# Stacking the high and low embedding rows in one product, and one value unit ahead of a tile's transposes

## What was changed

The 39 embedding rows are laid out twice on the partitions, at 0 to 38 and at 64 to 102, with zero rows between them, and the selection of one image (37 columns) beside them, in one array of 103 x 293 that comes in one transfer instead of two. ScalarE repeats the selection for 16 images when it copies it. VectorE rounds all 103 rows to their high part, and in the lower copy puts the low part in its place. One product of 103 rows then adds both parts. The first value unit stands ahead of the transposes of the fourth tile instead of behind them.

```diff
-        emb_sb = sb("emb_sb", [EMB_ROWS, D], f32)
-        sel_sb = sb("sel_sb", [EMB_ROWS, TOKENS], f32)
-        sel_r = sb("sel_r", [EMB_ROWS, TOKENS], f32r, ...)
-        emb_hi = sb("emb_hi", [EMB_ROWS, D], f32r, ...)
-        emb_lo = sb("emb_lo", [EMB_ROWS, D], f32r, ...)
+        emb_sb = sb("emb_sb", [ALL_ROWS, D + SEQ], f32)     # ALL_ROWS = 64 + 39
+        sel_r = sb("sel_r", [ALL_ROWS, TOKENS], f32r, ...)
+        emb_parts = sb("emb_parts", [ALL_ROWS, D], f32r, ...)
...
             act.dma_start(emb_sb[:, :], emb).then_inc(emb_in, 16)
-            act.dma_start(sel_sb[:, :], emb_sel).then_inc(emb_in, 16)
...
-            act.wait_ge(emb_in, 32)
-            act.activation(sel_r[:, :], sel_sb[:, :], ACT.Copy).then_inc(sel_ready, 1)
+            act.wait_ge(emb_in, 16)
+            act.activation(sel_r[:, :].rearrange("p (i s) -> p i s", i=IMAGES),
+                           emb_sb[:, D:D + SEQ].unsqueeze(1).to_broadcast([ALL_ROWS, IMAGES, SEQ]), ACT.Copy).then_inc(sel_ready, 1)
...
-            dve.wait_ge(emb_in, 32)
-            dve.tensor_copy(emb_hi[:, :], emb_sb[:, :]).then_inc(emb_hi_ready, 1)
+            dve.wait_ge(emb_in, 16)
+            dve.tensor_copy(emb_parts[:, :], emb_sb[:, 0:D]).then_inc(emb_hi_ready, 1)
             dve.wait_ge(emb_hi_ready, 1)
-            dve.tensor_tensor(emb_lo[:, :], emb_sb[:, :], emb_hi[:, :].bitcast(f32), ALU.subtract).then_inc(emb_ready, 1)
+            dve.tensor_tensor(emb_parts[LOW_ROWS:ALL_ROWS, :], emb_sb[LOW_ROWS:ALL_ROWS, 0:D],
+                              emb_parts[LOW_ROWS:ALL_ROWS, :].bitcast(f32), ALU.subtract).then_inc(emb_ready, 1)
...
             def add_rows(t):
                 s, n = TILES[t]
                 dst = bank[EMBED_BANKS[t]][0:n, 0:D]
-                mm(dst, sel_r[:, s:s + n], emb_hi[:, :], start=False, stop=False)
-                mm(dst, sel_r[:, s:s + n], emb_lo[:, :], start=False, stop=True).then_inc(patch_mm, 1)
+                mm(dst, sel_r[:, s:s + n], emb_parts[:, :], start=False, stop=True).then_inc(patch_mm, 1)
...
-            transpose_ln(NT - 2)
-
             pe.wait_ge(h_ready, len(V_BANKS))
             project_v(0)
+            transpose_ln(NT - 2)
             project_v(1)
             transpose_ln(NT - 1)
```

More of the change, by code:

```diff
@@ L22 @@
 EMB_ROWS = SEQ + 2
+LOW_ROWS = 64
+ALL_ROWS = LOW_ROWS + EMB_ROWS
 TILES = [(s, min(128, TOKENS - s)) for s in range(0, TOKENS, 128)]
@@ L42, with build @@
 PARTS = 2 * EXPERTS + 2
-def build(nc, patches, wT, emb, emb_sel, consts, wq, wk, wv, bqk, bv, wo, bo, rw, rb, w1, b1, w2, b2, sums, out):
+def build(nc, patches, wT, emb, consts, wq, wk, wv, bqk, bv, wo, bo, rw, rb, w1, b1, w2, b2, sums, out):
     f32, f32r, bf16, u32 = mybir.dt.float32, mybir.dt.float32r, mybir.dt.bfloat16, mybir.dt.uint32
@@ L135, in build @@
         maskR = sb("maskR", [128, 4, W3], bf16)
-        emb_sb = sb("emb_sb", [EMB_ROWS, D], f32)
-        sel_sb = sb("sel_sb", [EMB_ROWS, TOKENS], f32)
-        sel_r = sb("sel_r", [EMB_ROWS, TOKENS], f32r, r_e + 4 * 2 * 1024)
-        emb_hi = sb("emb_hi", [EMB_ROWS, D], f32r, r_e + 4 * (2 * 1024 + TOKENS))
-        emb_lo = sb("emb_lo", [EMB_ROWS, D], f32r, r_e + 4 * (2 * 1024 + TOKENS + D))
+        emb_sb = sb("emb_sb", [ALL_ROWS, D + SEQ], f32)
+        sel_r = sb("sel_r", [ALL_ROWS, TOKENS], f32r, r_e + 4 * 2 * 1024)
+        emb_parts = sb("emb_parts", [ALL_ROWS, D], f32r, r_e + 4 * (2 * 1024 + TOKENS))
         bqk_sb = sb("bqk_sb", [128, 2, PAIRS], f32)
@@ L1402, in constants @@
             c[row, C_MR:C_MR + W3][mine] = 0.0
-    sel = np.zeros((EMB_ROWS, IMAGES, SEQ), np.float32)
+    sel = np.zeros((EMB_ROWS, SEQ), np.float32)
     for i in range(SEQ):
-        sel[i, :, i] = 1.0
-        sel[SEQ if i else SEQ + 1, :, i] = 1.0
-    return c, sel.reshape(EMB_ROWS, TOKENS)
+        sel[i, i] = 1.0
+        sel[SEQ if i else SEQ + 1, i] = 1.0
+    return c, sel
 def kernel(x, L0_tok_W, L0_tok_b, L0_tok_class_token, L0_tok_pos_embedding, L0_attn_Wq, L0_attn_bq, L0_attn_Wk,
@@ L1423 @@
     consts, sel = constants()
+    emb = np.zeros((ALL_ROWS, D + SEQ), np.float32)
+    for first_row in (0, LOW_ROWS):
+        emb[first_row:first_row + SEQ, 0:D] = np.asarray(L0_tok_pos_embedding)[0]
+        emb[first_row + SEQ, 0:D] = np.asarray(L0_tok_b)
+        emb[first_row + SEQ + 1, 0:D] = np.asarray(L0_tok_class_token)[0, 0]
+        emb[first_row:first_row + EMB_ROWS, D:] = sel
     arrays = {
@@ L1426 @@
         "wT": np.asarray(L0_tok_W).T.reshape(PC, 128, D).transpose(1, 0, 2),
-        "emb": np.concatenate([np.asarray(L0_tok_pos_embedding)[0], np.asarray(L0_tok_b)[None],
-                               np.asarray(L0_tok_class_token)[0]]),
-        "emb_sel": sel, "consts": consts,
+        "emb": emb, "consts": consts,
         "wq": L0_attn_Wq, "wk": L0_attn_Wk, "wv": L0_attn_Wv,
```

## The computation

```python
proj = jnp.einsum('bnk,dk->bnd', patches, W) + b
cls = jnp.broadcast_to(class_token, (B, 1, proj.shape[-1]))
out = jnp.concatenate([cls, proj], axis=1) + pos_embedding
...
V = (x @ Wv + bv).reshape(B, N, N_HEAD, V_DIM)      # x = _layernorm(out)
```

## Baseline

| what | value |
|---|---|
| time, median of 3 runs | 189.84 us (189.79 to 189.96) |
| the profiled execution | 190.04 us, its span 188.2 us |
| TensorE busy | 181.1 us, 96% of the span |
| VectorE busy | 115.3 us (61%) |
| ScalarE busy | 111.0 us (59%) |
| GpSimd busy | 83.5 us (44%) |
| mean granted TensorE clock | 0.994 of full speed |

### Its profile

The page is one execution under the profiler, slowest core; times in us unless marked ns, Lnnn a source line. Parts: engine busy times, 40 slices in busy tenths (PEclk is TensorE's granted clock), DMA queues, the critical chain, the costliest instruction groups (busy, mean ns, idle before and its releaser), DMA issues.

```text
span 188.2 us, 4236 instructions
## 1 busy us (share of the span) xinstructions
PE 181.1 (96%) x1569; PEld 163.7 (87%) x1569; DVE 115.3 (61%) x278; ACT 111.0 (59%) x382; POOL 83.5 (44%) x79
## 2 busy tenths in 40 slices
PE   7899999999999999998899999999999999999991
PEld 2588887899988888987799999999899999999991
DVE  0745664600266777788847778887457556655653
ACT  3155885166487766668859342675947665865700
POOL 1038859498023333335541034223315758394600
PEclk9999999999999999999999999999999999999997
DMA  5999917756500000029210048899019899321324
GB/s 180 361 408 414 354 26 212 165 138 260 186 5 0 0 3 0 5 51 386 81 73 26 0 158 290 288 388 349 2 22 347 253 340 373 75 28 17 72 78 129
DMA packets 18203, 30.79 MB, mean 164 GB/s; under 512 B 1630, under 2 KB 13621, under 8 KB 18091
## 3 DMA queue, kind: packets, MB, share of 16 engines
q1 hardware_dynamic: 16848, 28.77, 45.3%
q0 software_dynamic: 672, 0.59, 2.4%
q10 hardware_dynamic: 664, 1.18, 1.8%
HBM read 26.31 MB, written 1.80 MB: 149 GB/s over the span
## 4 chain that ended last, share of the span: by engine, by line
PE 79%; ACT 8%; DVE 5%; DMA 4%; issue 1%; DVEq 0%; SPq 0%; ACTq 0%
PE bank L1327 15%; PE bank L1343 12%; PE bank L1061 12%; PE bank L1163 8%; ACT e_sb L536 7%; PE bank L1035 7%; PE bank L1206 4%; DMA patches_sb<-patches 4%; PE bank L1143 3%; PE bank L1126 2%; DVE neg_max L742 2%; PE bank L1018 2%; PE bank L984 2%; PE bank L1114 1%; PE bank L1354 1%; PE bank L990 1%
## 5 line engine op out<-in xcount | busy, mean ns | idle before, releaser
L536 ACT ACTIVATE e_sb<-bank,neg_max 111x111 f32<-111x111 f32 (+1 forms) x96 | 31.7, 354 | 13.3 <-DVE neg_max L742 13.3
L392 POOL TENSOR_TENSOR e_sb<-e_sb,row_inv 111x444 f32<-111x444 f32 (+1 forms) x24 | 20.1, 845 | 35.9 <-DVE row_inv L761 35.9
L1327 PE MATMUL bank<-xe_sb,w 128*128 128x93 f32 x256 | 29.8, 275 | 0.2 <-issue 0.2
L1327 PEld LDWEIGHTS bank<-xe_sb,w 128*128 128x128 f32 x256 | 29.2, 192 | 0.5 <-issue 0.4
L424 POOL TENSOR_TENSOR w_lo<-w,w_hi 128x1024 fp32r<-128x1024 f32 x8 | 21.3, 2666 | 9.3 <-ACT w_hi L599 5.9
L599 ACT ACTIVATE w_hi<-w 128x1024 fp32r<-128x1024 f32 x16 | 16.0, 1050 | 9.7 <-PE bank L1343 9.7
L1061 PE MATMUL bank<-lnT_hi,w_hi 128*128 128x296 f32 x64 | 20.7, 324 | 0.2 <-DVE kT_sb L775 0.2
L536 ACT ACTIVATION_READ_ACCUMULATOR e_sb<-bank,neg_max 111x1 f32 (+1 forms) x96 | 20.8, 217 | 0.0
L640 ACT ACTIVATE bank<-bank,b_sb 128x93 f32<-128x93 f32 x64 | 15.8, 313 | 6.0 <-PE bank L1327 6.0
L1061 PE MATMUL bank<-lnT_hi,wqk_lo 128*128 128x296 f32 x64 | 19.2, 299 | 0.0
L1061 PE MATMUL bank<-lnT_lo,w_hi 128*128 128x296 f32 x64 | 19.0, 298 | 0.0
(11 more groups left out here) (161 smaller groups left out, 455.1 us busy)
## 6 DMA issues: line engine op xcount, KB each, us to landing
w<-w SPq DMA_DIRECT2D x16, 1024.0 KB, 7.4
patches_sb<-patches SPq DMA_DIRECT2D x4, 384.0 KB, 8.0
w_raw<-wv SPq DMA_DIRECT2D x1, 1024.0 KB, 10.8
w_raw<-wq SPq DMA_DIRECT2D x1, 1024.0 KB, 13.5
w_raw<-wk SPq DMA_DIRECT2D x1, 1024.0 KB, 16.2
wo_sb<-wo SPq DMA_DIRECT2D x1, 1024.0 KB, 18.5
wT_sb<-wT ACTq DMA_DIRECT2D x2, 384.0 KB, 5.2
b_sb<-b SPq DMA_DIRECT2D x1, 744.0 KB
```

The costliest lines, as they stand in the source:

```text
L392: pool.tensor_tensor(e, e, row_inv[0:n, g % 2, b, :].unsqueeze(2).to_broadcast([n, 4, n]), ALU.mult).then_inc(norm_ready, 1)
L536: act.activation(e_sb[0:n, g % 2, b, j, 0:n], score_bank(g, b)[0:n, j * W3:j * W3 + n], ACT.Exp, bias=neg_max[0:n, g % 2, b, j:j + 1], acc ...
L1327: last = mm(bank[UP_BANKS[q]][:, k * CAP:(k + 1) * CAP], w1_sb[e][:, c, hc * 128:(hc + 1) * 128], xe_sb[:, c, e, :], start=c == 0, stop=c ...
```

## On the chip

The kernel now needs 7.5% more time.

| kernel | time, median | range |
|---|---|---|
| before | 189.90 us (4 runs) | 189.79 to 190.10 |
| changed | 204.19 us (4 runs) | 203.68 to 204.82 |

The changed kernel is slower: ratio 1.0754, 95% interval 1.0725 to 1.0783. The profiled execution took 203.93 us, its span is 202.1 us, and the mean granted TensorE clock is 0.963 of full speed (before: 0.994).

What follows compares the result with a forecast made beforehand. TensorE was taken to bound the stretch from 9 to 50.7 us; it alone would be 2.1 us earlier, but VectorE's normalisation leaves 1.3: 189.84 - 1.3 = 188.5 us, range 187.9 to 189.3.

Steps and rivals of the forecast that it cites:

- the single load had room: Ahead of the first row product: the selection's copy was over at 9.5 us, 2.4 before its use.
- a late load: Combined load of 103 partitions gates the first tile: 4 us later would end near 190.2 us; slower kernel 0.05.
- The stall at the change of height: TensorE, row products and transposes: 0.2 us at each change between 39-row and 128-row operands, none above 64 rows.
- this 0.22: Forecast time in us of the transposes behind the stacked product in tiles 2 and 3, beside 0.12 for the product.
- its own 0.37: Time in us read from the old profile for the two transposes behind a tile's two row products.
- VectorE as the limit of the gain: Fifth tile's normalisation ends at 23.3 us; TensorE, alone 2.1 us earlier, waits 0.6 there, leaving 1.3 us gained.

## Afterwards

### Why the prediction was wrong

The forecast was 188.5 us, a gain of 1.3; the changed kernel took 204.19 us against 189.90, a loss of 14.3.

**The main cause.** The single load of the stacked array has 103 rows, and one DMA engine of 16 moved all of them, one row every 0.19 us. The array landed at 24.48 us; before, the two loads of 39 rows each had landed at 8.75. ScalarE's copy of the selection, VectorE's split of the embeddings and the first row product all wait for it, and with the first row product the first tile's statistics and everything behind. TensorE paused from 11.1 to 25.4 us, and the first row product came 13.53 us later than before, of the 13.9 us by which the spans differ. With nine rows of zeros added to that array, 112 in all, and nothing else altered, the array landed at 8.55 us and the kernel took 188.49 us. With three rows added, 106 in all, two engines shared the load, it landed at 14.81 us, and the kernel took 195.06 us. The kernel before, with its embeddings padded from 39 to 41 rows, a prime, went from 189.83 to 193.99 us.

The Trainium skill, page "DMA: Bandwidth & Descriptors", section "Why a DMA increments its semaphore by 16 and not by 1", states that a transfer issued from ScalarE or SyncE is spread over the largest number of engines, up to 16, that divides the slowest dimension of both sides, and names 127 partitions as a case of one engine. The traces agree: 13 landings for 39 rows, 1 for 103 and for 41, 2 for 106, 16 for 112.

**The step that failed.** The prediction argued that the selection's copy had been over at 9.5 us, 2.4 us before its use, so that the single load had room. That took the landing time of the old loads over to the new one and gave no reason why a load of another shape should land then. The bytes are about the same (118 KB after, 129 KB before), but bytes did not set it: with 128 KB in 112 rows, more than the 118 KB, the array landed at 8.55 us. The number of rows set it. The prediction did name a late load as its strongest way to a slower kernel, but put it at 4 us, with 190.2 us for the whole, and gave a slower kernel a chance of 0.05; the load was 15.7 us late (24.48 against 8.75). No row stood behind those 4 us.

**The stall at the change of height held.** The prediction read 0.2 us at each change between operands of 39 and of 128 rows and expected none with 103. In the changed kernel the row product and the two transposes behind it take 0.34 us in tile 3 (0.12 + 0.22), where the two products and the transposes took 0.81. (The prediction used this 0.22 without a working; its own 0.37 less a stall of 0.2 makes 0.17.) The Trainium skill, page "TensorEngine Tiling (Array Packing)", section "Tiling Modes", says that a change of the tiling mode drains TensorE, and lists modes of 32, 64 and 128 rows. The trace agrees, with a stall of about 0.2 us between 39 and 128 rows and none between 103 and 128.

**VectorE as the limit of the gain held, with the waits differently sized.** The prediction gave TensorE alone 2.1 us, but only 1.3 to the kernel, since VectorE's normalisation of the fifth tile would hold it back for 0.6 us. With 112 rows loaded the gain is 1.34 us (189.83 to 188.49). TensorE waits 0.42 us there, and the transposes of the fifth tile start at 22.91 us, not 23.3, as that execution's first row product was 0.4 us earlier than the one profiled before (11.46 against 11.87 us). So it is in part luck that 188.49 us meets the forecast of 188.5. From the first row product to the start of these transposes 1.29 us were gained (11.45 against 12.74), as forecast; but behind their wait they took 0.35 us in place of 0.14, which leaves 1.07 for the value units (from the first row product 11.81 us against 12.88). The rest of the gain in that execution lies ahead of the first row product, where TensorE in the kernel before had waited twice 0.26 us for loads.

**The order is half of that gain.** With 112 rows loaded and the first value unit put back behind the fourth tile's transposes the kernel took 189.16 us: the order gives 0.67 us of the 1.34. The prediction left that share unnamed.

**The clock was left out.** While TensorE paused, its granted clock fell from 1.00 to 0.50 (between 16 and 17 us, after it had stood still since 11.1) and came back near 30 us; tile 2's patch products took 4.03 us where their number at tile 3's pace takes 2.2. That, some 1.9 us, used up what the stacked product and the order had saved behind the load: from the first row product to the fifth tile's transposes the changed kernel needs 13.05 us, the kernel before 12.74.

### What to carry to other kernels

Before two loads are merged, look at the number of rows as well as at the bytes: 41 and 103 rows, which no number from 2 to 16 divides, moved on one engine and 106 on two, while nine rows of zeros, up to 112 and so a multiple of 16, brought all 16 engines in (the kernel took 188.49 us in place of 204.19). For a small load that gates a long chain, read its landing from the trace of the kernel that has it; the landing of another shape says little. A merge that is good for the engines can be lost in the transfer, so try the parts alone: here the product, the order and the padded load were together worth 1.34 us, and the shape of the load cost 15.7 (204.19 - 188.49).

### What the runs showed that was not expected

One row of the 103 took 0.052 us, but they started 0.166 us apart until about 11 us and 0.21 us after 13 us. Over those stretches the bulk transfers were under way on the other queue; their rows took 0.121 us (3,072 bytes) and later 0.166 us (4,096 bytes) in the median; 0.052 + 0.121 = 0.173 and 0.052 + 0.166 = 0.218. So small and bulk rows seem to alternate one for one on the engine; the records do not name the engine, so this is argued from the sums. The Trainium skill, page "DMA: Bandwidth & Descriptors", section "Queues, rings and completion order", says that each engine takes turns between the queues that have work for it, a whole packet at a time, typically of some 9 to 17 descriptors. The trace agrees on the turns; it records each row as a packet, and by the sums above a turn held about one row.

The bulk transfers paid as well, since each is complete only when its last share is: of the load of `wv` 15 shares had landed by 14.24 us and the last at 16.93, of `wq` 15 by 18.24 and the last at 22.14. Before, the last share came 0.7 us behind the others for both. Of the pages before (first fence) and after (second), operation, size, and us from issue to landing:

```profile
w_raw<-wv SPq DMA_DIRECT2D x1, 1024.0 KB, 10.8
w_raw<-wq SPq DMA_DIRECT2D x1, 1024.0 KB, 13.5
```

```profile
w_raw<-wv SPq DMA_DIRECT2D x1, 1024.0 KB, 12.6
w_raw<-wq SPq DMA_DIRECT2D x1, 1024.0 KB, 16.8
```

In the kernel before with 41 rows TensorE was back at work from 14.81 us on, at full clock, and the clock fell to half only then, near 16 us, and came back between 19 and 20. So a pause of 3.4 us cost twice. The first row product was 2.94 us later (14.81 against 11.87), and tile 2's patch products behind it took 3.77 us in place of 2.33, another 1.44, together 4.38 of the 4.5 us between the two profiled executions.
